# Routing with the router's weights stationary: 512 tokens per matmul, four groups in one bank

### What is the reference?

```python
x = x + 0.5 * ffn(layernorm(x))      # T = 4096 rows, D = 256
x = x + attn(layernorm(x))
x = x + 0.5 * ffn(layernorm(x))

def ffn(flat):
    router_logits = flat @ router_w + router_b          # D x E, E = 8
    router_probs = softmax(router_logits)
    topk_probs, topk_idx = top_k(router_probs, 2)
    weights = zeros_like(router_probs).at[rows, topk_idx].add(topk_probs)
    shared_out = gelu(flat @ sw1 + sb1) @ sw2 + sb2
    # plus, weighted, gelu(flat @ rw1[e] + rb1[e]) @ rw2[e] + rb2[e] of the two chosen experts
```

### What does the change do?

The router's high and low weights lie in the middle of a frame of zeros, 224 columns wide per half of D. A window of 128 columns of that frame is the stationary operand. The window is moved by 32 columns per group, so that the 16 logit rows of a group land at partitions 0, 32, 64 or 96, and four groups add into one PSUM bank without disturbing each other. The turned rows, high and low, stream 512 at a time: four matmuls per group in place of sixteen narrow ones (four tiles, two halves of D, high and low rows). ScalarE copies each bank of four groups to SBUF, TensorE turns it back with four transposes, and VectorE adds bias, high and low part for each half of the tokens. The frame is zeroed once, at the start of the kernel.

```diff
-            dve.tensor_copy(k.router_parts[:, :, 0, :], k.router_w[:, :, :]).then_inc(router_split, 1)
+            high, low = (k.router_slide[:, :, ROUTER_AT + E * n:ROUTER_AT + E * (n + 1)] for n in range(2))
+            dve.memset(k.router_slide[:, :, :].bitcast(F32), 0.0).then_inc(router_split, 1)
             dve.wait_ge(router_split, 1)
-            dve.tensor_tensor(k.router_parts[:, :, 1, :], k.router_w[:, :, :], k.router_parts[:, :, 0, :].bitcast(F32), ALU.subtract)
+            dve.tensor_copy(high, k.router_w[:, :, :]).then_inc(router_split, 1)
+            dve.wait_ge(router_split, 2)
+            dve.tensor_tensor(low, k.router_w[:, :, :], high.bitcast(F32), ALU.subtract)
...
+            def logits_copy(q):
+                act.wait_ge(logits_routed, q + 1)
+                act.activation(routed[q], routed_ps[q], ACT.Copy).then_inc(logits_copied, 1)
...
                 x_high(g)
                 if g == G - 3:
                     w.w1_high(act, 0)
+                if g == G - 2:
+                    logits_copy(0)
+            logits_copy(1)
...
-            dve.wait_ge(logits_done, G)
-            link(dve.tensor_tensor(logits[:, :, :], logit_ps[:, :, 0, :], by_expert(k.router_b[:, :]), ALU.add))
-            link(dve.tensor_tensor(logits[:, :, :], logits[:, :, :], logit_ps[:, :, 1, :], ALU.add))
+            for q, ps in enumerate(logit_ps):
+                tiles = slice(GT * ROUTED * q, GT * ROUTED * (q + 1))
+                of_groups = logits[:, tiles, :].rearrange("p (v t) e -> p v t e", v=ROUTED)
+                dve.wait_ge(logits_done, q + 1)
+                for v in range(ROUTED):
+                    last = dve.tensor_tensor(of_groups[:, v, :, :], ps[:, v, :, 0:E],
+                                             k.router_b[:, :].unsqueeze(1).to_broadcast([P, GT, E]), ALU.add)
+                link(last)
+                link(dve.tensor_tensor(of_groups, of_groups, ps[:, :, :, E:2 * E], ALU.add))
...
+                q, v = g // ROUTED, g % ROUTED
+                at = ROUTER_AT - ROUTER_STEP * v
                 pe.wait_ge(lo_done, g + 1)
-                for t in range(GT * g, GT * (g + 1)):
-                    for kd in range(KD):
-                        toks = slice(t * P, (t + 1) * P)
-                        pe.matmul(logit_ps[:, t, :, :].rearrange("p n e -> p (n e)"), k.xT_hi[:, kd, toks],
-                                  k.router_parts[:, kd, :, :].rearrange("p n e -> p (n e)"), start=(kd == 0), stop=False,
-                                  skip_group_check=True)
-                        last = pe.matmul(logit_ps[:, t, 0, :], k.xT_lo[:, kd, toks], k.router_parts[:, kd, 0, :],
-                                         start=False, stop=(kd == KD - 1), skip_group_check=True)
+                for kd in range(KD):
+                    for n in range(2):
+                        last = pe.matmul(routed_ps[q], k.router_slide[:, kd, at:at + P], (k.xT_hi, k.xT_lo)[n][:, kd, g * GN:(g + 1) * GN],
+                                         start=(v == 0 and kd == 0 and n == 0), stop=(v == ROUTED - 1 and kd == KD - 1 and n == 1))
+                if v == ROUTED - 1:
+                    last.then_inc(logits_routed, 1)
+
+            def turn_logits(q):
+
+                pe.wait_ge(logits_copied, q + 1)
+                for t in range(GT):
+                    last = pe.transpose((route_ps[:, :], turn_ps[:, 0, :])[q][:, t * P:(t + 1) * P], routed[q][:, t * P:(t + 1) * P],
+                                        k.ident[:, :])
                 last.then_inc(logits_done, 1)
...
             route(G - 2)
+            turn_logits(0)
             route(G - 1)
+            turn_logits(1)
             pe.wait_ge(w.w1_split, 1)
             shared_first(0)
             count()
```

More of the change, by code:

```diff
@@ L99 @@
 assert (HALVES + 1) * CYCLE > JOBS >= HALVES * CYCLE
+ROUTED = 4
+ROUTER_STEP = P // ROUTED
+ROUTER_AT = P - ROUTER_STEP
 EPS = 1e-5
@@ L344, in ffn @@
         b2_loaded = [sem(f"b2_loaded{at}") for at in range(CYCLE)]
-        logit_ps = route_ps[:, :].rearrange("p (t n e) -> p t n e", n=2, e=E)
+        routed_ps = [hid_ps[:, q, :] for q in range(G // ROUTED)]
+        routed = [area(early_bufs[3], GN * q, GN) for q in range(G // ROUTED)]
+        logit_ps = [bank.rearrange("p (t v c) -> p v t c", t=GT, v=ROUTED) for bank in (route_ps[:, :], turn_ps[:, 0, :])]
         rank_ps = route_ps[:, 0:TE].rearrange("p (t e) -> p t e", e=E)
@@ L363, in ffn @@
         hi_done, lo_done, logits_done = sem("hi_done"), sem("lo_done"), sem("logits_done")
+        logits_routed, logits_copied = sem("logits_routed"), sem("logits_copied")
         chain, exp_in, exp_out = sem("chain"), sem("exp_in"), sem("exp_out")
@@ L1699, in macaron @@
         k.earlier, k.ones_b = sb("earlier", [P, P], BF16), sb("ones_b", [P, P], BF16)
-        k.router_parts = sb("router_parts", [P, KD, 2, E], F32R)
+        k.router_slide = sb("router_slide", [P, KD, ROUTER_AT + P], F32R)
         k.descending = sb("descending", [P, E])
```

### Where does the old version spend its time?

One profiled execution on the slowest core, in us unless ns is written; L12 is line 12 of the kernel. 1 busy time (PEld: TensorE's weight loads), 2 busy tenths in 40 slices (PEclk: granted clock), 3 DMA queues, 4 the chain that ended last, 5 costly groups with the idle time before them and its releaser, 6 DMA issues. The chain is left out here.

```text
span 1312.3 us, 22276 instructions
## 1 busy us (share of the span) xinstructions
PE 1147.0 (87%) x7259; PEld 1040.8 (79%) x7259; DVE 867.8 (66%) x1749; ACT 693.7 (53%) x1160; POOL 464.3 (35%) x497
## 2 busy tenths in 40 slices
PE   3999999999996199999999999789899999999930
PEld 3988889988896178888888888679798888889930
DVE  4368766666664467977987886654785666666617
ACT  3453466666663155465556556373444666666600
POOL 3200337777764311211111111140005377777520
PEclk8599999999999589999999999757899999999965
DMA  6100236656662311101000000040004466666519
GB/s 229 65 1 1 85 113 201 202 193 192 190 193 83 133 32 33 33 0 32 32 2 30 0 1 0 2 146 16 0 5 128 142 191 206 190 192 196 171 66 354
DMA packets 88138, 133.94 MB, mean 102 GB/s; under 512 B 9060, under 2 KB 57096, under 8 KB 88072
## 3 DMA queue, kind: packets, MB, share of 16 engines
q1 hardware_dynamic: 68256, 87.84, 21.1%
q0 software_dynamic: 14976, 40.91, 10.1%
q10 hardware_dynamic: 4840, 4.36, 1.0%
HBM read 100.05 MB, written 33.03 MB: 101 GB/s over the span
## 5 line engine op out<-in xcount | busy, mean ns | idle before, releaser
L396 POOL DMA_INDIRECT ffn_rows_in<-xn_rows,slot_tokens x156 | 179.4, 1150 | 240.9 <-issue 131.9
L844 PE MATMUL ffn_out_ps<-ffn_w_hi,ffn_h_hi 128*128 128x256 f32 x880 | 254.8, 290 | 8.0 <-DVE ffn_w_lo L255 7.7
L844 PE MATMUL ffn_out_ps<-ffn_w_lo,ffn_h_hi 128*128 128x256 f32 x880 | 250.7, 285 | 0.0
L844 PE MATMUL ffn_out_ps<-ffn_w_hi,ffn_h_lo 128*128 128x256 f32 x880 | 250.5, 285 | 0.0
L404 POOL DMA_INDIRECT slot_y<-ffn_rows_out,slot_outs x156 | 171.5, 1099 | 151.1 <-DVE ffn_rows_out L606 113.3
L575 DVE TENSOR_TENSOR ffn_h_lo<-ffn_h,ffn_h_hi 128x512 fp32r<-128x512 f32 (+1 forms) x248 | 147.6, 626 | 98.4 <-ACT ffn_h_hi L505 98.2
L505 ACT ACTIVATE ffn_h_hi<-ffn_h 128x512 fp32r<-128x512 f32 (+1 forms) x248 | 138.9, 585 | 119.4 <-PE ffn_out_ps L844 119.3
L844 PEld LDWEIGHTS ffn_out_ps<-ffn_w_hi,ffn_h_hi 128*128 128x128 f32 x880 | 170.3, 194 | 9.4 <-DVE ffn_w_lo L255 8.1
L844 PEld LDWEIGHTS ffn_out_ps<-ffn_w_lo,ffn_h_hi 128*128 128x128 f32 x880 | 170.6, 194 | 0.5
L844 PEld LDWEIGHTS ffn_out_ps<-ffn_w_hi,ffn_h_lo 128*128 128x128 f32 x880 | 170.3, 194 | 0.0
L496 ACT ACTIVATE ffn_h<-ffn_hid_ps,job_b 128x512 f32<-128x512 f32 (+1 forms) x184 | 112.0, 621 | 86.5 <-PE ffn_hid_ps L831 74.0
(11 more groups left out here) (291 smaller groups left out, 2715.7 us busy)
## 6 DMA issues: line engine op xcount, KB each, us to landing
ffn_w_in<-in_rw SPq DMA_DIRECT2D x92, 512.0 KB, 3.9
xn_rows<-ffn_early SPq DMA_DIRECT2D x16, 512.0 KB, 2.9
attn_expert_out<-slot_y SPq DMA_DIRECT2D x8, 1024.0 KB, 5.5
ffn_combine_got<-slot_y SPq DMA_DIRECT2D x8, 1024.0 KB, 9.7
ffn_b_in<-in_rb SPq DMA_DIRECT2D x46, 128.0 KB, 4.1
x<-in_x SPq DMA_DIRECT2D x4, 1024.0 KB, 7.2
out_x<-x ACTq DMA_DIRECT2D x8, 512.0 KB, 8.9
ffn_rows_in<-xn_rows,slot_tokens POOLq DMA_INDIRECT x156, 3.4
```

Of the source, the lines that this page charges most:

```text
L396: pool.indirect_dma_start(rows_in[j.at][:, t, :], None, dram["xn_rows"], bass.IndirectOffsetOnAxis(ap=k.slot_tokens[:, j.cols + t:j.cols + ...
L844: last = pe.matmul(out_ps[:, t // 2, (t % 2) * D:(t % 2 + 1) * D], h[:, c, t * P:(t + 1) * P], w2[:, c, :], start=(c == 0 and n == 0 and t ...
```

### How fast was the old version?

| | |
|---|---|
| time, median of 3 runs | 1313.47 us (1310.88 to 1314.61) |
| profiled execution, its own time | 1314.0 us |
| its span | 1312.3 us |
| granted TensorE clock, mean | 0.914 |
| TensorE busy (matmul) | 1147.0 us, 87% |
| TensorE busy (weight load) | 1040.8 us, 79% |
| VectorE busy | 867.8 us, 66% |
| ScalarE busy | 693.7 us, 53% |
| GpSimd busy | 464.3 us, 35% |

### What was expected?

TensorE was taken to bound the router stage before, the normalising chain after. Gains of 6 us (second layer), 6 to 7 (first) and 1 (clock), less 0.5 cost, made 13.5 us off: 1300.0 us, range 1295.5 to 1305.5.

### What happened to the run time?

The kernel now needs 1.5% less time.

The kernel takes 1294.34 us (median of 4 runs, 1291.14 to 1294.87) against 1313.84 us of the kernel before in the same comparison (1310.88 to 1314.61): the ratio is 0.9845, 95% interval 0.9826 to 0.9863, that is 19.5 us less. The prediction said 1300.0 us, 1295.5 to 1305.5. A run more than 1.5% above the fastest of the same kernel counts as slow and is not compared; in what follows this holds for two runs of one kernel, 1331.05 and 1333.60 us.

A forecast was written before the change was run, and what follows sets the result against it.

The forecast's parts named there:

- TensorE paces the stage before: Router stage of both feed-forward layers: TensorE sets the pace, busy 36.94 of 38 us, 5.04 us a group.
- the normalising chain holds it at 4.13 us a group: Router stage after the change: statistics, GpSimd, scale, high and low part set the pace, 4.13 us against TensorE's 5.04.
- What the tail costs: End of second layer's router stage: last scale starts near 882.6, last logits at 894.1, 6 us earlier than before.
- Denser streaming may raise the clock sooner: TensorE's granted clock: wider matmuls may bring the upper level earlier, counted as 1 us of gain.
- 6 to 7: First layer's router stage: runs the same code as the second and should give 6 to 7 us.
- The memset and the split additions cost 0.5 us: Added work: zeroing the frame and splitting the logit additions cost about 0.5 us in all.
- Everything behind moves along whole: After the router stage: work bound by TensorE and VectorE starts from its end and shifts unchanged; no separate size.
- The 13 us that the prediction gave the two layers: Router stages of both layers: 6 us in the second and 6 to 7 in the first, without the clock's 1 us.

### Why the prediction came out on the right side, and 6 us short

The main cause of the 19.5 us is that TensorE no longer paces the routing stage, the stage in which the rows are normalised, turned and multiplied by the router's weights, 512 tokens (a group) at a time. From the first scale of a layer (ScalarE's step of the normalising) to its last logits the stage went from 48.2 to 37.6 us and from 44.7 to 36.3 us, 19.1 us together, of a difference of 19.8 us between the spans. The matmuls of the routing take less of TensorE in two ways, and both count: four per group in place of sixteen, and, which the prediction gave 1 us, a granted clock that goes up in the stage (0.50 before, 0.74 after in the second layer; 0.55 before, 0.95 after from 20 to 60 us in the first).

**TensorE paces the stage before: right.** It was busy 97% of the time from 862 to 900 us, and its turns (the transposes of a group) came 5.04 us apart while the scales could come every 4.13. In the changed kernel it is busy 69% of the second layer's stage and waits for the scale.

**Then the normalising chain holds it at 4.13 us a group: right.** In the second layer two groups of scale stayed 8.26 us apart, and its last scale starts 26.92 us after its first in both kernels. With every routing matmul issued twice the middle of that stage moved by nothing, and the three routings at its end cost 3 us a layer. So what is left of the stage is the chain plus a tail, and a still cheaper routing could win only in the tail.

**What the tail costs: the step that failed.** The prediction laid out the end of the second layer at the lower clock, 11.5 us from the start of the last scale to the last logits. For the clock it said "Denser streaming may raise the clock sooner; I count 1 us for it". That term was mis-sized. The tail took 9.35 us in the second layer (882.65 - 873.30) and 8.33 us in the first (52.00 - 43.67). Against 11.5 us that is 2.2 and 3.2 us, 5.3 us together where 1 was counted, and the range reached only 4.5 us below the forecast. In the second layer the last turn still took 1.97 us and the first routing matmuls came 0.43 us apart, as the prediction had them; from 878.7 us on most came 0.23 to 0.24 us apart. In the first layer the last turn took 1.09 us and all of the tail's routing ran at the upper clock. That is the greater part of the miss.

That the clock makes the difference, a run shows in which the router's weights were stationary as in the change, but the tokens came 128 at a time, sixteen matmuls a group. The same code, within one execution, took 16.9 us for its tail in the first layer, at a granted clock of 0.50, and 10.6 us in the second, at 1.00. Four matmuls in place of sixteen spare 1.7 us a group at the lower clock (3.4 less 1.7), three groups in the tail: 16.9 less 5.1 leaves 11.8 us, an estimate of the changed kernel's tail had the clock stayed low, near the 11.5 us laid out.

**The first layer: "6 to 7" was low by more than the clock.** It gave 10.6 us. Besides the 3.2 us, the last scale came 0.7 us sooner after the first one (29.22 us for 29.93), since the high parts, which ScalarE takes from the turned rows between two scales, no longer waited for TensorE's late turns.

**The memset and the split additions cost 0.5 us: not found.** The memset of the frame took 0.43 us, but the first scale of the kernel started at 14.45 us, before it had been 14.66. From the last logits to the next step the split additions took 0.84 us, the two long ones 0.91 us.

**Everything behind moves along whole: not quite, and a loss hides in it.** The shared expert's first 24 matmuls, which come next, now ran at the upper clock from the start, but TensorE then waited 2.5 us in each layer for VectorE to choose the experts. From the last logits to the count of tokens it was 8.05 and 7.43 us before, 7.85 us in both layers after: what the clock gave there was given back. Part of the wait is new. One subtraction of VectorE takes 1.58 us in both layers where it took 0.42 before:

```profile
901.79 0.42 DVE L638 TENSOR_TENSOR ffn_early<-ffn_early,ffn_top 128x256 f32<-128x256 f32 x1
```

```profile
882.85 2.40 POOL L263 TENSOR_TENSOR ffn_w_lo<-ffn_w_in,ffn_w_hi 128x1024 fp32r<-128x1024 f32 x1 [7.37 <-ACT ffn_w_hi L254]
...
883.94 1.58 DVE L662 TENSOR_TENSOR ffn_early<-ffn_early,ffn_top 128x256 f32<-128x256 f32 x1
```

It now runs while GpSimd computes the low part of a weight, and ends 0.27 us after it. Before the change GpSimd did this at 892.43 us in the second layer, well ahead of the last logits; now it waits for a copy of ScalarE that stands behind the copy of the last logits. That the overlap is the reason was not tested; it would be 1.2 us a layer.

**How far the clock, and how far the work.** The kernel before with eight useless 512-column matmuls added per group, 128 in all, took 1309.21 us, one run, less than each of seven runs without them: the clock stayed up in the first layer's stage, and there the sixteen narrow matmuls took 1.7 instead of 3.4 us a group. With four useless ones per group two runs took 1304.79 and 1319.53 us, at mean clocks of 0.938 and 0.924. With 128 tokens at a time and as many matmuls as before, the fastest run (1291.39 us, clock 0.942) equalled the fastest of the change and the others took 1299 to 1302 us at 0.929 to 0.938. The "TensorE: Matmul & The Clock Gate" page of the Trainium skill, section "Part 1: The HAM clock gate", says that "the default state is throttled, and activity releases the throttle". In the changed kernel the clock did rise while the routing matmuls ran one behind the other. But in the kernel before TensorE's matmul row was busy 10.00 of 10 us from 30 to 60 us, with 8- and 16-column matmuls between the turns, and the clock stayed at 0.50. The Trainium skill's "Trainium Kernel Development and Optimization", section "Performance Expectations", calls matmul busy time a bad metric for the distance to the roofline, because matmuls are pipelined. The trace of the kernel before agrees: its routing matmuls last 0.36 us and start every 0.21 us, and the row read 97% for a stage that the change made shorter.

How the 19.5 us divide between work and clock was not measured by a run that keeps the changed kernel at the lower clock. The 13 us that the prediction gave the two layers before its 1 us for the clock are an estimate for that case, worked out from the kernel before. The mean clock of a whole run does not settle it either: the kernel before took 1313.5 and 1314.5 us at 0.914, and 1311.21 to 1315.71 us at 0.928 to 0.934. What makes the clock fall in one run and not in another of the same kernel stays open.

### What carries over to other kernels?

When TensorE is nearly always busy in a stage, look at the granted clock of that stretch and at the columns per matmul before pricing anything. Here a stage of 8- and 16-column matmuls, each with a 128x128 weight load of its own, ran at 0.50, and with 512 columns a matmul at 0.74 and 0.95, so the change moved both the work and the clock. Price the stage at both levels, and let the range reach to both. Then find the chain that takes over, since past it only the tail of the stage is left to win.

### What did the hardware show that was not expected?

Useless work did not slow a kernel: with 128 wide matmuls more its one run took 1309.21 us against 1311.21 to 1315.71 us, as the granted clock went from 0.50 to 1.00 in the first layer's stage. And the level can change within a stage: with half as many added, the stage began at 1.00 and ended at 0.50 in one profiled run, with TensorE busy 9.56 to 10.00 of every 10 us from 30 to 60 us. One VectorE subtraction took 1.58 us instead of 0.42 where it ran beside a GpSimd subtraction, and ended 0.27 us after it in both layers; the reason was not tested.
